# A graph layer's attention gather in three split products per head on Trainium2, with the low parts made on VectorE

## The chip, the cores and the metric

One core of a Trainium2 chip (trn2) runs the whole program. The metric is the device time of one execution in microseconds. PE is TensorE, PEld its weight loads, DVE VectorE, ACT ScalarE, POOL GpSimd, SP SyncE, which issues the loads. SBUF is the on-chip memory, PSUM the memory into which PE writes.

## The reference

Two graph layers over 4096 nodes with 128 features and one signed, weighted adjacency matrix `adj` (4096 x 4096, float32, few entries off zero). Cut to what matters:

```python
# layer 0, heads i = 0..2 of the attention; node_adj = edge_adj = adj without its diagonal
hW = h @ W
hp = (node_adj > 0) @ hW;  hm = (node_adj < 0) @ hW
e_plus  = leaky_relu(concat([hp, hm], 1) @ a, 0.2)[:, 0]
e_minus = leaky_relu(concat([hm, hp], 1) @ a, 0.2)[:, 0]
att = where(edge_adj > 0, e_plus[None, :], -9e15)
att = where(edge_adj < 0, e_minus[None, :], att)
att = softmax(att, axis=1)
edge_support += att * edge_adj @ hW          # mean over the three heads
# then two GRU cells: one on node_adj @ h, one on edge_support; x = layernorm(x + de * cell + dn * cell)
# layer 1
A = adj + I;  d = sum(A, 1) ** -0.5
x = layernorm(x + relu((d[:, None] * A * d[None, :]) @ (x @ W1.T)))
```

## The kernel before

The 4096 columns of the transposed matrix go in 8 chunks of 512 (`CHUNK`), and within a chunk in 32 tiles of 128 (`TILES`); four tiles are a group of 1 MB. All engines run in-order lists of their own, tied by semaphores written out by hand, and the order of the instructions in the source is their order on the engine.

**Stage one** (`score_phase`) computes neighbour sums and scores. [...] It also splits `x_rows` (x by rows, all 32 tiles) into `x_high` and `x_low`. `x_rows` itself is a tensor of the whole program. The loads come from `adj_t`, whose runs are one tile's 128 columns times 4 (2 KB).

**The attention stage** (`attention_phase`). A table of exponentials per head is built first, on a grid, and each row's largest score picks an entry (`choose`). Then for each tile m of the 256:

- `look(m)` (L997): PE multiplies the table by the chosen entries, 32 rows for each of three heads, into `ps_look` (three banks, one buffer).
- `weigh(m)` (L855): DVE multiplies `ps_look` by the adj tile, for all heads in one instruction of 1536 columns, into one of three buffers of `weighted`.
- `gather(m)` (L1006): PE multiplies x_rows by `weighted` in fp32, one product per head, summed over a chunk in three banks `ps_gathered`.

The masks of the next chunk run beside that: ACT takes signs of a group (`mask_group`, L692) and PE sums the table over them (`sum_group`, L980). ACT also sums the rows of adj (`sum_rows`, L699, 2048 columns a time), which the second layer wants. Once per chunk come the denominators: PE spreads a head's sum over 128 rows (L1016), ACT copies it to `inverse` (L712), DVE inverts it in four pieces (`invert`, L876), three heads, twelve pieces. In the next chunk DVE scales the gathered sums (`scale`, L887), and PE projects by `w` (`project`, L1023), summing the heads in one bank `ps_misc`, which ACT copies and stores (L719). The `misc_of_...` functions count who uses that bank in which order. SP loads adj in a ring of 11 groups from `adj_c` (8 KB runs, L576) and the rows in halves (L584). POOL clears the diagonal (L636).

**The cells and the second layer** (`update_phase`): first the two GRU cells run over 8 chunks, in split products, with DVE mixing the cells into `x_rows` (L1445) by the diagonal; then the second layer: per group ACT rounds (L1377), DVE makes low parts (L1408), PE does three products per tile (L1659 to L1661), loads from `adj_t` (L1229); per chunk eight small steps for its own rows (L1668) and for the output (L1645). Before the first cell, w is split, the low part by DVE (L1419).

Of the kernel before, what the change touches and what calls it, by code (L numbers as in the profile page):

```python
# [37 lines left out]
ROW_HALVES = 2  # L38
# [39 lines left out]
def score_phase(nc, io, dram, x_rows, flag):  # L78
# [7 lines left out]
    with ExitStack() as stack:  # L86
        sbuf, psum, semaphore = memory(nc, stack)
        RING = 4
        x_high = sbuf("p0_x_high", [P, TILES, H], F32R)
        x_low = sbuf("p0_x_low", [P, TILES, H], F32R)  # L90
# [10 lines left out]
        adj_t = sbuf("p0_adj_t", [P, RING, ROWS, GROUP, P])  # L101
        high = sbuf("p0_high", [P, RING, ROWS, GROUP, P], F32R)
        low = sbuf("p0_low", [P, 2, ROWS, GROUP, P], F32R)
        signs = sbuf("p0_signs", [P, RING, ROWS, GROUP, P], BF16)
        negative = sbuf("p0_negative", [P, 2, ROWS, GROUP, P], BF16)
# [56 lines left out]
        def _(sync):  # L162
# [8 lines left out]
            def load_chunk(c):  # L171

                for g in range(GROUPS):
                    slot = g % RING

                    wait(sync, parts_ready, GROUPS * c + g - RING + 1)
                    sync.dma_start(
                        adj_t[:, slot],
                        io["adj_t"][bass.ds(c * ROWS, ROWS), :, g * GROUP:(g + 1) * GROUP, :]
                        .rearrange("j p c r -> p j c r")).then_inc(in_adj[slot], 16)  # L180
# [179 lines left out]
        def _(pe):  # L360
# [23 lines left out]
            def chunk(c, half, former):  # L384
# [5 lines left out]
                for g in range(GROUPS):  # L390
                    slot = g % RING
                    pe.wait_ge(parts_ready, GROUPS * c + g + 1)
                    for k in range(GROUP):
                        t = g * GROUP + k
                        first, final = t == 0, t == TILES - 1
                        adj_high, adj_low = high[:, slot, :, k, :], low[:, g % 2, :, k, :]
# [5 lines left out]
                    for k in range(GROUP):  # L402
                        t = g * GROUP + k
                        first, final = t < 2, t >= TILES - 2
                        for kind, mask in ((NEG, negative[:, g % 2, :, k, :]), (SIGNED, signs[:, slot, :, k, :])):
# [17 lines left out]
def attention_phase(nc, io, dram, x_rows, flag):  # L423
# [5 lines left out]
    with ExitStack() as stack:  # L429
        sbuf, psum, semaphore = memory(nc, stack)  # L430
        ADJ = 11
        MASKS = 2
        HALVES = ROW_HALVES
        HALF_ROW = N // HALVES
        WEIGHTED = 3
# [4 lines left out]
        row_parts = sbuf("p1_row_parts", [P, HALVES, TILES])  # L440

        with ExitStack() as plain:
            place, _, _ = memory(nc, plain)
            any_rows = place("p1_any_rows", [P, N])
# [19 lines left out]
        spread = sbuf("p1_spread", [GRID_ROWS, HEADS, P])  # L464
# [5 lines left out]
        adj_t = sbuf("p1_adj_t", [P, ADJ, GROUP, CHUNK])  # L470
        mask = sbuf("p1_mask", [P, MASKS, GROUP, CHUNK], F32R)
# [4 lines left out]
        spare = sbuf("p1_spare", [P, HALF_ROW], BF16)  # L476
# [6 lines left out]
        weighted = sbuf("p1_weighted", [P, WEIGHTED, HEADS, CHUNK])  # L483
        stage = sbuf("p1_stage", [P, 2, HALF_ROW])
        inverse = sbuf("p1_inverse", [P, HEADS, CHUNK])
        gathered = sbuf("p1_gathered", [H, HEADS, CHUNK])

# [5 lines left out]
        in_const = semaphore("p1_in_const")  # L493
        in_any_rows = semaphore("p1_in_any_rows")
# [19 lines left out]
        in_adj = [semaphore(f"p1_in_adj{i}") for i in range(ADJ)]  # L514
# [20 lines left out]
        weighed = semaphore("p1_weighed")  # L535
        gathered_part = semaphore("p1_gathered_part")
        head_done = semaphore("p1_head_done")
        inverted = semaphore("p1_inverted")
        scaled = semaphore("p1_scaled")
# [4 lines left out]
        def misc_of_denominator(c, h):  # L544


            return 5 * c + 1 + h

        def misc_of_projection(c):
            return 5 * (c + 1) if c < CHUNKS - 1 else 5 * CHUNKS - 1  # L550

        def misc_of_choice(c):
            return 5 * c - 1 if c else 0
# [4 lines left out]
        def _(sync):  # L558
# [12 lines left out]
            def load_adj(n):  # L571

                c, g = divmod(n, GROUPS)
                if n >= ADJ:
                    sync.wait_ge(weighed, GROUP * (n - ADJ + 1))
                sync.dma_start(adj_t[:, n % ADJ], io["adj_c"][c, g]).then_inc(in_adj[n % ADJ], 16)  # L576

# [1215 lines left out]
```

## Time and profile before

| | us |
|---|---|
| median of 3 runs (lowest to highest) | 1614.09 (1608.64 to 1617.15) |
| the profiled execution | 1612.81 |
| its span | 1611.0 |
| PE busy in the span | 1476.2 (92%) |
| DVE busy | 1085.7 (67%) |
| ACT busy | 719.5 (45%) |
| POOL busy | 71.8 (4%) |

The span is that of the instructions; the execution's own time is 1.8 us longer. Busy time counts an engine's instructions, and the records of matmuls overlap, so their mean length is more than the distance from one to the next. In the timeline the first column is the start, the second the length of one instruction or of a merged row of several (x6). "[1.44 <-PE ...]" is the time the engine sat idle before it and what ended that. [...]

### The profile page before, as it was taken

What the parts mean: (1) busy time and instruction counts of PE and PEld (TensorE: products, weight loads), DVE (VectorE), ACT (ScalarE), POOL (GpSimd) and SP (SyncE); (2) the same over time, 40 slices, a digit from 0 to 9 for tenths busy, and PEclk for the clock granted to TensorE, in tenths of its full rate; (3) what the DMA queues carried; (4) which work ended last, traced back from release to release, by engine and by line L of the source; (5) the groups of instructions that cost most, each with busy time, mean ns of one, the idle gap of its engine ahead of it and who ended that gap; (6) DMA issues with size and microseconds to landing.
All of it is one profiled execution on the core that took longest, in us unless ns stands there. A gap on an engine that the chain in (4) does not pass through costs nothing. (4 is left out here: it accounts for less than half of the span.)

```text
span 1611.0 us, 14552 instructions
## 1 busy us (share of the span) xinstructions
PE 1476.2 (92%) x5312; PEld 771.8 (48%) x5312; DVE 1085.7 (67%) x1059; ACT 719.5 (45%) x610; POOL 71.8 (4%) x68
## 2 busy tenths in 40 slices
PE   6999999269999999999999999999999688489997
PEld 5655555134444444444444444444433266368776
DVE  4888888545656656656657557557556478988886
ACT  5989998172222232233133233223112155667664
POOL 0000000000000000000000000000000034120100
PEclk9999999679999999999999999999999899799999
DMA  8988886554433443334443344434121334399995
GB/s 283 288 269 270 268 273 227 171 228 157 157 147 121 157 163 151 138 135 157 157 160 119 148 160 157 157 126 186 60 80 57 102 99 141 114 307 353 335 336 177
DMA packets 102983, 293.61 MB, mean 182 GB/s; under 512 B 7068, under 2 KB 12540, under 8 KB 86316
## 3 DMA queue, kind: packets, MB, share of 16 engines
q1 hardware_dynamic: 99228, 286.42, 50.7%
q10 hardware_dynamic: 3696, 6.42, 1.1%
q8 instruction: 35, 0.57, 0.2%
q14 instruction: 24, 0.20, 0.0%
HBM read 286.40 MB, written 6.42 MB: 182 GB/s over the span
## 5 line engine op out<-in xcount | busy, mean ns | idle before, releaser
L1006 PE MATMUL p_ps_gathered<-p_weighted,x_rows 128*128 128x512 f32 x1536 | 722.5, 606 | 0.0
L855 DVE TENSOR_TENSOR p_weighted<-p_ps_look,p_adj_t 128x1536 f32<-128x1536 f32 x256 | 449.8, 1757 | 360.0 <-PE p_ps_look L997 360.0
L1006 PEld LDWEIGHTS p_ps_gathered<-p_weighted,x_rows 128*128 128x128 f32 x1536 | 275.6, 189 | 301.7 <-issue 294.7
L692 ACT ACTIVATE p_mask<-p_adj_t 128x2048 fp32r<-128x2048 f32 x64 | 121.3, 1904 | 158.4 <-PE p_ps_sums L980 135.8
L324 DVE TENSOR_TENSOR p_low<-p_adj_t,p_high 128x2048 fp32r<-128x2048 f32 x64 | 146.3, 2286 | 33.7 <-PE p_ps_masks L407 29.8
L1408 DVE TENSOR_TENSOR p_low<-p_adj_t,p_high 128x2048 fp32r<-128x2048 f32 x64 | 144.9, 2289 | 28.7 <-ACT p_high L1377 28.5
L997 PEld LDWEIGHTS p_ps_look<-p_chosen,p_table 32*128 32x128 f32 x768 | 48.1, 181 | 194.9 <-DVE p_weighted L855 105.4
L1377 ACT CAST p_high<-p_adj_t 128x2048 fp32r<-128x2048 f32 x63 | 120.0, 1911 | 36.5 <-DMA p_adj_t<-in_adj_t 35.2
L997 PE MATMUL p_ps_look<-p_chosen,p_table 32*128 32x512 f32 x768 | 129.1, 497 | 2.8 <-DVE p_weighted L855 2.0
L215 ACT CAST p_high<-p_adj_t 128x2048 fp32r<-128x2048 f32 x64 | 121.4, 1897 | 22.0 <-DVE p_scores L308 17.3
L712 ACT ACTIVATE p_inverse<-p_ps_misc,p_tiny 128x512 f32<-128x512 f32 x24 | 16.5, 688 | 256.0 <-PE p_ps_misc L1016 256.0
L1659 PE MATMUL p_gate<-p_high,p_scaled_high 128*128 128x512 f32 x256 | 103.6, 405 | 24.0 <-DVE p_low L1408 13.5
L699 ACT ACTIVATE p_spare<-p_stage 128x2048 bf16<-128x2048 f32 x64 | 121.6, 1900 | 8.4 <-DMA p_stage<-in_adj 4.9
L216 ACT ACTIVATE p_signs<-p_adj_t 128x2048 bf16<-128x2048 f32 x64 | 122.1, 1907 | 0.0
L397 PE MATMUL p_ps_sums<-p_high,p_x_high 128*128 128x512 f32 x256 | 108.7, 424 | 12.4 <-DVE p_negative L327 12.4
L398 PE MATMUL p_ps_sums<-p_low,p_x_high 128*128 128x512 f32 x256 | 101.6, 397 | 0.0
L399 PE MATMUL p_ps_sums<-p_high,p_x_low 128*128 128x512 f32 x256 | 101.5, 397 | 0.0
L1661 PE MATMUL p_gate<-p_high,p_scaled_low 128*128 128x512 f32 x256 | 100.8, 394 | 0.0
L1660 PE MATMUL p_gate<-p_low,p_scaled_high 128*128 128x512 f32 x256 | 100.8, 394 | 0.0
L876 DVE RECIPROCAL p_inverse<-p_inverse 128x128 f32<-128x128 f32 x96 | 90.5, 942 | 0.0
L980 PE MATMUL p_ps_sums<-p_mask,p_table_cols 128*96 128x512 f32 x256 | 77.0, 425 | 4.3 <-ACT p_mask L692 3.7
L397 PEld LDWEIGHTS p_ps_sums<-p_high,p_x_high 128*128 128x128 f32 x256 | 48.5, 189 | 55.3 <-DVE p_negative L327 29.0
(134 smaller groups left out, 1220.1 us busy)
## 6 DMA issues: line engine op xcount, KB each, us to landing
p_adj_t<-in_adj_t SPq DMA_DIRECT2D x128, 1024.0 KB, 5.7
p_adj_t<-in_adj_c SPq DMA_DIRECT2D x64, 1024.0 KB, 4.7
p_stage<-in_adj SPq DMA_DIRECT2D x64, 1024.0 KB, 6.9
p_diag<-in_diag_row ACTq DMA_DIRECT2D x8, 256.0 KB, 4.5
p_x_cols<-in_x_cols SPq DMA_DIRECT2D x1, 2048.0 KB, 7.9
neighbour_sums<-p_sums ACTq DMA_DIRECT2D x8, 256.0 KB, 4.2
edge_support<-p_support_t ACTq DMA_DIRECT2D x8, 256.0 KB, 3.8
p_inputs<-neighbour_sums SPq DMA_DIRECT2D x8, 256.0 KB, 2.9
```

The costliest lines, as they stand in the source:

```text
L215: nc.scalar.copy(high[:, slot], adj_t[:, slot]).then_inc(high_ready, 1)
L216: nc.scalar.activation(signs[:, slot], adj_t[:, slot], ACT.Sign).then_inc(signs_ready, 1)
L324: nc.vector.tensor_tensor(low[:, g % 2], adj_t[:, slot], high[:, slot].bitcast(F32), ALU.subtract)
L397: nc.tensor.matmul(ps_sums[half][:], x_high[:, t, :], adj_high, start=first, stop=False)
L692: nc.scalar.activation(mask[:, n % MASKS], adj_t[:, n % ADJ], ACT.Sign).then_inc(masked, 1)
L699: nc.scalar.activation(spare[:], stage[:, r % 2], ACT.Copy, accum_out=row_parts[:, half, t:t + 1]).then_inc(rows_summed, 1)
L855: nc.vector.tensor_tensor(weighted[:, m % WEIGHTED], ps_look[:], adj_t[:, n % ADJ, k].unsqueeze(1).broadcast_to([P, HEADS, CHUNK]), ALU.mu ...
L997: last = nc.tensor.matmul(ps_look[:, h], table[rows, t * P:(t + 1) * P], chosen[rows, c % 2], start=True, stop=True)
L1006: last = nc.tensor.matmul(ps_gathered[h][:], x_rows[:, t, :], weighted[:, m % WEIGHTED, h], start=t == 0, stop=t == LAST)
L1377: nc.scalar.copy(high[:, slot], adj_t[:, slot]).then_inc(high_ready, 1)
L1408: nc.vector.tensor_tensor(low[:, slot], adj_t[:, slot], high[:, slot].bitcast(F32), ALU.subtract).then_inc(low_ready, 1)
L1659: nc.tensor.matmul(bank, scaled_high[:, t, :], adj_high, start=t == 0, stop=False)
```

## The change

- **Gather.** `weighted` (two buffers instead of three) stays float32. ACT copies it to `weighted_high` (float32r, `high_part`), DVE subtracts the two to `weighted_low` (`low_parts`), one instruction each of 1536 columns for all heads. PE does three float32r products per head: high by x_high, high by x_low, low by x_high. `x_high` and `x_low` of stage one stay in memory for this, and `x_rows` is no longer kept: stage one and the GRU stage load it each for themselves.
- **Order.** PE looks two tiles ahead (`LEAD`); a look waits for the multiply before it. In a chunk's first and last tile the heads go one after another (1, 2, 0).
- **Denominators and projection by rows.** The denominators come as 128 rows by 4 by 3 numbers, in one bank, one small reciprocal per chunk. The gathered sums of a head are copied out unscaled (`take_head`, ACT or DVE), projected by rows, scaled by DVE in place; POOL adds the three heads in two steps, PE turns the sum, ACT stores it.
- **Ring.** adj comes in pairs of tiles (512 KB), 20 of them, with masks 18 ahead, on five semaphores; masks and mask sums go by pairs. The rows of adj are summed in quarters.
- **Layout.** Stage one and the second layer load from `adj_c` too, and their tiles are contiguous 512 columns.

The core of the diff:

```diff
-        adj_t = sbuf("p0_adj_t", [P, RING, ROWS, GROUP, P])
+        adj_t = sbuf("p0_adj_t", [P, RING, GROUP, CHUNK])
...
-                        io["adj_t"][bass.ds(c * ROWS, ROWS), :, g * GROUP:(g + 1) * GROUP, :]
-                        .rearrange("j p c r -> p j c r")).then_inc(in_adj[slot], 16)
+                        io["adj_c"][bass.ds(c, 1), g].rearrange("c p k r -> p (c k) r")).then_inc(in_adj[slot], 16)
...
-        ADJ = 11
+        PAIR = 2
+        ADJ = 20
+        SIGNALS = 5
+        AHEAD = 18
...
+            def add_two(c):
+                pool.wait_ge(misc_taken, misc_of_head(c, 1) + 1)
+                nc.gpsimd.tensor_tensor(added[:, 0].rearrange("p j h -> p (j h)"), gathered[:, 0],
+                                        gathered[:, 1], ALU.add).then_inc(two_added, 1)
...
+            def high_part(m):
+                act.wait_ge(weighed, m + 1)
+                if m >= LEAD:
+                    act.wait_ge(high_used, m - LEAD + 1)
+                    act.wait_ge(low_ready, vector_lows(m - LEAD + 1))
+                nc.scalar.copy(weighted_high[:, m % LEAD], weighted[:, m % LEAD]).then_inc(high_ready, 1)
...
             def weigh(m):
...
-                if m >= WEIGHTED:
-                    dve.wait_ge(gathered_part, m - WEIGHTED + 1)
+                if m >= LEAD:
+                    dve.wait_ge(high_ready, m - LEAD + 1)
+                    dve.wait_ge(low_ready, vector_lows(m - LEAD + 1))
                 dve.wait_ge(looked, m + 1)
...
+            def low_parts(m):
+                dve.wait_ge(high_ready, m + 1)
+                if m >= LEAD:
+                    dve.wait_ge(gathered_part, m - LEAD + 1)
+                nc.vector.tensor_tensor(weighted_low[:, m % LEAD], weighted[:, m % LEAD],
+                                        weighted_high[:, m % LEAD].bitcast(F32), ALU.subtract) \
+                  .then_inc(low_ready, HEADS)
...
                     weigh(m)
-                    if 10 <= t < 10 + HEADS * ROWS:
-                        invert(c, (t - 10) // ROWS, (t - 10) % ROWS)
+                    if m:
+                        low_parts(m - 1)
+                    if t == 1 and c:
+                        take_head(c - 1, 2)
+                    if t in (5, 7, 9) and c:
+                        scale(c - 1, (t - 5) // 2)
+                    if t == 20:
+                        invert(c)
+                    if t == LAST - 3 and c < CHUNKS - 1:
+                        find_above(c + 1)
+                        keep_within(c + 1)
...
             def gather(m):
                 c, t = divmod(m, TILES)
-                for h in range(HEADS):
...
+                    for h in range(HEADS):
+                        product(h, x_high, weighted_high, True, False)
+                    for h in range(HEADS):
+                        last = product(h, x_low, weighted_high, False, False)
+                    last.then_inc(high_used, 1)
+                    pe.wait_ge(low_ready, vector_lows(m + 1))
+                    for h in range(HEADS):
+                        last = product(h, x_high, weighted_low, False, True)
                 last.then_inc(gathered_part, 1)
...
                 for m in range(CHUNKS * TILES):
                     c, t = divmod(m, TILES)
+                    if m + LEAD < CHUNKS * TILES:
+                        look(m + LEAD)
+                    i = m // PAIR + AHEAD
+                    if t % PAIR == 0 and i < CHUNKS * PAIRS:
+                        sum_pair(i)
+                    if t == LAST - 3 and c < CHUNKS - 1:
                         choose(c + 1)
                     gather(m)
-                    if t == 2 and c:
-                        project(c - 1)
-                    if t in (7, 11, 15):
-                        denominator(c, (t - 7) // GROUP)
+                    if t in (2, 4, 6) and c:
+                        project(c - 1, t // 2 - 1)
+                    if t == 10 and c:
+                        turn_sum(c - 1)
+                    if t == 14:
+                        sum_denominators(c)
...
+            sync.dma_start(x_rows[:], io["x"].rearrange("(t p) h -> p t h", p=P)).then_inc(in_x_rows, 16)
...
+            dve.wait_ge(in_x_rows, 16)
             dve.wait_ge(w_high_ready, 1)
             nc.vector.tensor_tensor(w_low[:], w[:], w_high[:].bitcast(F32), ALU.subtract) \
```

## Rows read from the trace of the kernel before

**Rows 1.** The windows: stretch, length, busy us (count) by engine, clock, DMA share, GB/s.

```profile
40.00:280.00 240.00, 230.08 (x1226) 139.46 (x1225) 207.98 (x178) 217.25 (x126) 0.00 (x0) 1.00 0.84 268
...
328.00:330.00 2.00, 0.29 (x2) 0.29 (x3) 1.97 (x3) 1.34 (x2) 0.00 (x0) 0.50 0.99 410
...
340.00:342.00 2.00, 1.16 (x4) 0.57 (x4) 0.00 (x0) 2.00 (x3) 0.32 (x1) 1.00 0.99 410
...
573.00:688.00 115.00, 115.00 (x334) 47.39 (x333) 69.44 (x49) 33.41 (x29) 1.70 (x4) 1.00 0.39 149
...
1440.00:1460.00 20.00, 20.00 (x98) 16.86 (x97) 16.62 (x12) 13.83 (x13) 1.48 (x1) 1.00 1.02 359
```

**Rows 2.** The timeline: one tile of the attention loop.

```profile
1218.69 0.50 PE L997 MATMUL p_ps_look<-p_chosen,p_table 32*128 32x512 f32 x3
...
1219.12 2.84 PE L1006 MATMUL p_ps_gathered<-p_weighted,x_rows 128*128 128x512 f32 x6
1219.32 1.76 DVE L855 TENSOR_TENSOR p_weighted<-p_ps_look,p_adj_t 128x1536 f32<-128x1536 f32 x1 [0.59 <-PE p_ps_look L997]
...
1220.99 0.94 DVE L876 RECIPROCAL p_inverse<-p_inverse 128x128 f32<-128x128 f32 x1
...
1221.90 0.51 PE L997 MATMUL p_ps_look<-p_chosen,p_table 32*128 32x512 f32 x3
```

**Rows 3.** The timeline of PE in the second layer's products.

```profile
1450.07 0.39 PE L1659 MATMUL p_gate<-p_high,p_scaled_high 128*128 128x512 f32 x1
...
1454.60 0.39 PE L1661 MATMUL p_gate<-p_high,p_scaled_low 128*128 128x512 f32 x1
1454.83 1.05 PE L1645 MATMUL p_gate<-p_w,p_gathered 128*128 128x128 f32 x8
```

**Rows 4.** The groups by line and shape: busy us, mean ns, idle before.

```profile
L699 ACT ACTIVATION_READ_ACCUMULATOR p_spare<-p_stage 128x1 f32 x64 | 12.1, 189 | 0.0
L1293 ACT CAST p_inputs_high<-p_inputs 128x1536 fp32r<-128x1536 f32 x8 | 11.9, 1484 | 9.8 <-DMA p_inputs<-in_x_cols 9.8
...
L673 ACT ACTIVATE p_powers<-p_powers 96x1024 f32<-96x1024 f32 x4 | 4.2, 1057 | 21.7 <-DVE p_powers L829 21.7
```

**Rows 5.** The timeline where the attention loop begins.

```profile
348.68 0.69 DVE L863 TENSOR_SCALAR p_above<-p_ps_sums 96x512 bf16<-96x512 f32 x1 [16.57 <-PE p_ps_sums L980]
349.40 0.68 DVE L870 SCALAR_TENSOR_TENSOR p_within<-p_above,p_ps_sums 96x512 f32<-96x512 bf16 x1
...
351.31 1.76 DVE L855 TENSOR_TENSOR p_weighted<-p_ps_look,p_adj_t 128x1536 f32<-128x1536 f32 x1 [1.23 <-PE p_ps_look L997]
```

**Rows 6.** One line's and one tile's instructions: ns shortest/median/longest, first and last start.

```profile
L855 DVE TENSOR_TENSOR p_weighted<-p_ps_look,p_adj_t x256: 1744/1758/1759, 351.3 to 1261.0; 128x1536 f32<-128x1536 f32 x128
...
L1399 DVE TENSOR_TENSOR p_inputs_low<-p_inputs,p_inputs_high x8: 1744/1746/2850, 1279.9 to 1355.7; 128x1536 fp32r<-128x1536 f32 x8
```

**Rows 7.** The timeline of SP in the second layer: the stores it issues.

```profile
1448.68 0.41 SPq L1220 DMA_DIRECT2D out<-p_result  x1
...
1576.53 0.40 SPq L1220 DMA_DIRECT2D out<-p_result  x1
```

**Rows 8.** The timeline where the attention ends and the cells begin.

```profile
1261.00 1.76 DVE L855 TENSOR_TENSOR p_weighted<-p_ps_look,p_adj_t 128x1536 f32<-128x1536 f32 x1 [1.44 <-PE p_ps_look L997]
...
1270.51 0.34 ACTq L721 DMA_DIRECT2D edge_support<-p_support_t  x1
...
1280.06 0.43 SPq L1186 DMA_DIRECT2D p_inputs<-neighbour_sums  x1
...
1283.25 1.76 DVE L1419 TENSOR_TENSOR p_w_low<-p_w,p_w_high 128x1536 fp32r<-128x1536 f32 x1 [1.13 <-ACT p_w_high L1297]
```

**Rows 9.** The timeline in the cells: POOL and DVE side by side.

```profile
1300.08 1.64 POOL L1251 TENSOR_TENSOR p_change<-p_state,p_new 128x512 f32<-128x512 f32 x1 [2.84 <-ACT p_new L1314]
...
1300.49 2.85 DVE L1399 TENSOR_TENSOR p_inputs_low<-p_inputs,p_inputs_high 128x1536 fp32r<-128x1536 f32 x1
```

**Rows 10.** The page's DMA issues: count, size, us from issue to landing.

```profile
p_x_cols<-in_x_cols SPq DMA_DIRECT2D x1, 2048.0 KB, 7.9
```

## What the change does to the time, worked out ahead

> **What bounds the kernel now.** I read the windows by stage first, then the groups by line, then the timeline of single tiles. The attention stage is the largest: its loop over 256 tiles has its first multiply at 351.3 us [rows 5] and its last at 1261.0 [rows 8]. In it PE is busy in all 115 us of a chunk, DVE in 69 and ACT in 33 [rows 1], so PE bounds it. One tile shows why [rows 2]: from look to look 3.21 us, of which the three-head look takes 0.43 and the gather 2.78. Each fp32 product stands there as two records (x6 for three heads), and DVE's multiply, 1.76 us, is done long before its next look is there. Stage one has PE, ACT and DVE busy in 230, 217 and 208 of 240 us. The second layer has PE at 20 of 20 us with the DMA engines full, share 1.02 at 359 GB/s [rows 1]: two limits nearly level.
>
> **Gather, on PE.** In the second layer 20 float32r products of 128x512 start from 1450.07 to 1454.60, one each 0.227 us [rows 3]. Nine cost 2.04 us, plus the 0.22 us that the gather takes now beyond its six passes of 0.427 (2.78 less 2.56). The look stays at 0.43, and the mask sums, one per tile on average, at 0.23. PE then needs about 2.9 us per tile in place of 3.45; alone that would be 140 us less over 256 tiles.
>
> **Low parts, on DVE.** This term decides. DVE now does per tile the multiply and a subtract of 128x1536 with both inputs in SBUF. The instruction behind a multiply starts 1.67 us after it (1219.32 to 1220.99 [rows 2]): they overlap by 0.09. The subtract has the form of p_inputs_low, 1746 ns median [rows 6]. The next multiply waits for this very subtract on DVE's own semaphore, so it can't overlap; the two mask tests, tied in the same way, leave 0.03 us between them (348.68 + 0.69 to 349.40 [rows 5]). That makes 1.78, and 3.45 us per tile. It is more than PE's 2.9 and more than ACT's: one 1536-wide copy at 1.48, half a 1024-wide Sign (1.06, as the Exp of 1024) and half a row sum (1.06 + 0.19), 2.6 in all [rows 4]. So **DVE takes PE's place as the bound**, at PE's present pace.
>
> [...]
>
> Do the others reach DVE in time? With T the end of multiply m+1, look m+2 starts at T+0.06 and DVE can use it at T+0.69 (look to multiply 0.63 [rows 2]), while the subtract runs to T+1.7. PE's six high products end at T+2.4 in a tile with mask sums, the three low ones at T+3.1. A projection of one head (eight passes in 1.05 us, like L1645 [rows 3]) pushes PE to T+4.1 three times a chunk; the next look is then there at T+4.8, wanted at T+5.1. ACT's copy is ready at T+1.5, wanted at T+3.4. At a chunk's edge the heads are copied out by ACT, DVE, ACT while PE takes them in the order 1, 2, 0; I get PE free at T+7.3 and needed at T+7.5. The slack is thin, but no wait falls on DVE.
>
> Per chunk DVE also takes one head and does three scalings, two mask tests and one tiny reciprocal, in place of twelve reciprocals of 0.94 us that lay in its idle time [rows 2]. At 0.5 us net for each of 512 columns and 1.2 for the tests this is 3.3 us, seven times: 23 us.
>
> **Loop.** First multiply at 351.7 (masks in halves cost ACT 0.4 ahead of it), 255 x 3.45 = 880, plus 23, plus 1 for the first tiles, and 1.76 for the last multiply: 1257.5 us. Now it ends at 1261.0 + 1.76 = 1262.8. **The tail grows.** Now the store follows at 1270.51 [rows 8], 7.7 us after. Then: the last subtract ends at +3.4, the heads at +3.7 to 5.3, and behind them stands a chain over one psum bank: three times projection 0.95, scaling 0.7 and hand-overs (to +11.3), an addition on POOL (1.64 [rows 9]), the turn 0.75, the copy 0.6: 14.5. The store goes out at 1272.0. **POOL** now works beside DVE more often. A subtract of 2.85 us stands next to a POOL operation that began before it [rows 9], where 1.75 is usual; the multiply, one input of which is in PSUM, never exceeds 1.76 in 256 [rows 6]. The additions follow a scaling, run beside a multiply and end before the next subtract; the diagonal pieces fall anywhere. I take 2 us in all. Loop and tail end at 1274.0 against 1270.5: **+3.5 us**.
>
> **The cells** load x_rows again (2 MB), and DVE waits for it ahead of w_low (L1419). Its issue takes the place of the one at 1280.06, and 2 MB land in 7.9 us [rows 10], so at 1288.0; w_low starts at 1283.25 now [rows 8] and the first gates wait for it. **+4.7 us**, nothing hides it.
>
> **The second layer and the new layout.** The loads go from runs of 2 KB to 8 KB. The adj_t form fills the DMA engines at 359 GB/s, the adj_c form at 410 at a share of 0.99 [rows 1]. A chunk of 8.39 MB takes 25.6 us now (five chunks between the stores issued at 1448.68 and 1576.53 [rows 7]); at 410 GB/s its data need 20.5, and then PE binds: 96 x 0.227 plus two small steps of 0.9, 23.6. So 2.0 x 6 chunks = **-12.0 us**. Bounds: 0, if something other than the run length holds the rate, and 13.2, if the steps cost 0.8 as the one at 1454.60 to 1454.83 and its passes suggest [rows 3]. In stage one the same loads are ahead of ACT and PE already, and I take 0; half of the 10 us in which PE is idle there would be 5, and a cost below 0 has no reason. The pairs of the ring move the same bytes in DMAs of 512 KB; the ring loads 20 pairs ahead and masks read 18 ahead, so a load has three tiles, 10.3 us, against the 7.9 of 2 MB: 0.
>
> **Sum:** 3.5 + 4.7 - 12.0 = -3.8 on the profiled execution's 1612.8 us (span 1611.0; the median of the runs shown is 1614.1): **1609.0 us**. PE loses a sixth of its work and the time stays, since the low parts fill DVE to the same pace.
>
> **The rivals.** (a) *DVE's pace is worse*: neither instruction overlaps, 1.76 + 1.75 + twice 0.03, 3.57 us per tile. 0.12 x 256 = 31, giving 1640. For it: four waits now stand ahead of each multiply. Against: [rows 2]. It makes the kernel slower than before from 3.47 on, since 0.02 x 256 = 5 uses up what the sum leaves. Chance 0.2, with paces between. (b) *POOL holds DVE back*: each of four POOL steps per chunk delays a subtract by the 1.1 us of [rows 9]; 8 x 4 x 1.1 = 35, less my 2: 1642. Chance 0.06. [...] (c) *The change of layout doesn't do what it says*: 1609 + 12 = 1621. Chance 0.12. (d) *It also gives in stage one*: 1609 - 5 - 1.2 = 1603, and 1600 with POOL and the first tiles at nothing. Chance 0.24. (e) *The clock*: PE now rests 0.5 us in 3.45. [...] Against: at 340 us PE is busy 1.16 of 2 us at clock 1.0 [rows 1]. Chance 0.05. The forecast keeps 0.33.
>
> **How the numbers follow.** Range 1597 to 1641: (d) with its bounds below, (a) above. About 0.5% (8 us) is what can be told from no change against 1614.1, so faster ends at 1606 and slower begins at 1622. Faster: (d) and some of the forecast, 0.30. Same: the forecast and most of (c), 0.41. Slower: (a), (b), (e) and the rest of (c), 0.29.
>
> **What would show it.** Right: in the attention stage DVE busy over 0.97 and PE near 0.85 at clock 1.0, multiply to multiply 3.45 us, subtracts at 1.75; w_low waiting for x_rows; the second layer's chunks at 23.6 with a DMA share under 0.9. Wrong: DVE idle behind looks, subtracts over 2 us, or a chunk of the second layer still at 25.6.

## The result and the profile after

The changed kernel takes 1644.9 us (median, 1641.7 to 1653.0), the kernel before 1615.4 us (median, 1608.6 to 1617.2, with the runs added here). The ratio is 1.0202, 95% interval 1.016 to 1.0243: the change costs 29.5 us. I had forecast 1609.0, 3.8 us below the profiled execution of before, in a range of 1597 to 1641.

The profiled execution of the changed kernel took 1652.96 us (span 1651.2), the longest of its four. The page's groups, those of the attention loop:

```profile
L785 ACT CAST p_weighted_high<-p_weighted 128x1536 fp32r<-128x1536 f32 x256 | 379.3, 1482 | 297.8 <-DVE p_weighted L956 293.9
L956 DVE TENSOR_TENSOR p_weighted<-p_ps_look,p_adj_t 128x1536 f32<-128x1536 f32 x256 | 449.7, 1757 | 35.2 <-DVE p_weighted_low L964 21.2
L964 DVE TENSOR_TENSOR p_weighted_low<-p_weighted,p_weighted_high 128x1536 fp32r<-128x1536 f32 x256 | 448.2, 1751 | 0.0
L1127 PE MATMUL p_ps_gathered<-p_weighted_high,x_high 128*128 128x512 f32 x768 | 245.7, 421 | 0.6
L1116 PE MATMUL p_ps_look<-p_chosen,p_table 32*128 32x512 f32 x768 | 130.1, 500 | 124.5 <-DVE p_weighted L956 123.2
```

DVE's multiply (L956) and subtract (L964) last 1.757 and 1.751 us, as forecast. PE and ACT now wait for DVE: 123 us ahead of the looks, 294 us ahead of the high parts. DVE waits for neither, only for itself: 21.2 us ahead of the multiply, for its own subtract. The windows of one chunk of the loop, and those of stage one and the second layer (stretch, length, busy us with counts of PE, PEld, DVE, ACT, POOL, then granted clock as a share of full speed, DMA share, GB/s):

```profile
40.00:280.00 240.00, 230.05 (x1224) 139.26 (x1225) 207.89 (x178) 216.47 (x126) 0.00 (x0) 1.00 0.75 268
460.00:576.00 116.00, 102.66 (x453) 68.28 (x453) 111.96 (x72) 81.60 (x85) 7.24 (x6) 0.99 0.47 147
1500.00:1520.00 20.00, 18.53 (x89) 14.97 (x88) 16.62 (x21) 12.42 (x9) 2.12 (x1) 1.00 0.91 327
```

Against [rows 1], the loop has changed sides: DVE is busy 0.965 of it where it had 0.60, PE 0.885 where it had 1.0, and the clock is 0.99 where it had 1.00. The second layer moves its bytes no faster than before in this execution: 327 GB/s against 359 in the window of [rows 1]. The timeline of DVE at the end of the loop shows the pace:

```profile
1251.44 1.76 DVE L956 TENSOR_TENSOR p_weighted<-p_ps_look,p_adj_t 128x1536 f32<-128x1536 f32 x1 [0.20 <-DVE p_weighted_low L964]
1253.11 1.75 DVE L964 TENSOR_TENSOR p_weighted_low<-p_weighted,p_weighted_high 128x1536 fp32r<-128x1536 f32 x1
1254.95 1.76 DVE L956 TENSOR_TENSOR p_weighted<-p_ps_look,p_adj_t 128x1536 f32<-128x1536 f32 x1
1256.63 1.75 DVE L964 TENSOR_TENSOR p_weighted_low<-p_weighted,p_weighted_high 128x1536 fp32r<-128x1536 f32 x1
1258.58 1.76 DVE L956 TENSOR_TENSOR p_weighted<-p_ps_look,p_adj_t 128x1536 f32<-128x1536 f32 x1 [0.20 <-DVE p_weighted_low L964]
```

Multiply to subtract is 1.67 us, as in [rows 2]. Subtract to multiply is 1.84 (1253.11 to 1254.95) in odd tiles and 1.95 (1256.63 to 1258.58) in even ones, where I had 1.78. Two tiles take 7.14 us, one 3.57. Where the attention ends:

```profile
1283.92 1.76 DVE L956 TENSOR_TENSOR p_weighted<-p_ps_look,p_adj_t 128x1536 f32<-128x1536 f32 x1
...
1300.73 0.34 ACTq L813 DMA_DIRECT2D edge_support<-p_support_t  x1
...
1310.34 0.80 SPq L1363 DMA_DIRECT2D p_x_rows<-in_x  x1
1311.18 5.50 SPq L1345 DMA_DIRECT2D p_inputs<-neighbour_sums  x1
...
1320.53 1.76 DVE L1579 TENSOR_TENSOR p_w_low<-p_w,p_w_high 128x1536 fp32r<-128x1536 f32 x1 [8.47 <-DMA p_x_rows<-in_x]
```

Read at the same five marks (first and last multiply, last store of the attention, w_low, first store of a result), each kernel of this study gives the lengths below, in us. The third row, of a kernel told of further on, stands for all that share the code of their cells and second layer with the changed kernel.

| | first multiply at | loop | last multiply to store | store to w_low | w_low to first result | from there to the end |
|---|---|---|---|---|---|---|
| before [rows 5, 7, 8] | 351.3 | 909.7 | 9.5 | 12.7 | 165.4 | 162.3 |
| after | 354.4 | 929.5 | 16.8 | 19.8 | 166.3 | 164.3 |
| after, fewer waits | 356.7 | 905.8 | 16.8 | 19.7 | 166.1 | 155.7 |

The last column needs a word. Of the twelve kernels profiled here that have the new layout in the second layer, nine stand at 154.2 to 157.9 us, and three (after, and two told of below) at 161.6 to 164.6, each in the longest execution of its kernel. So the profiled execution of after carries some 9 us that its median doesn't: 40.2 us of difference between the spans, 29.5 between the medians.

### The profile page after: what moved, and what is told of

Same layout as the page of the kernel before. It is cut to its first block and busy times, and to the rows that moved or that the text cites. A ratio compares the mean times of both kernels' runs of the same rounds, so it can differ in the third digit from the quotient of the medians.

```text
span 1651.2 us, 18027 instructions
## 1 busy us (share of the span) xinstructions
PE 1376.2 (83%) x6272; PEld 937.1 (57%) x6272; DVE 1434.2 (87%) x1235; ACT 1106.3 (67%) x1058; POOL 108.7 (7%) x84
## 5 line engine op out<-in xcount | busy, mean ns | idle before, releaser
L785 ACT CAST p_weighted_high<-p_weighted 128x1536 fp32r<-128x1536 f32 x256 | 379.3, 1482 | 297.8 <-DVE p_weighted L956 293.9
L956 DVE TENSOR_TENSOR p_weighted<-p_ps_look,p_adj_t 128x1536 f32<-128x1536 f32 x256 | 449.7, 1757 | 35.2 <-DVE p_weighted_low L964 21.2
L964 DVE TENSOR_TENSOR p_weighted_low<-p_weighted,p_weighted_high 128x1536 fp32r<-128x1536 f32 x256 | 448.2, 1751 | 0.0
L1127 PE MATMUL p_ps_gathered<-p_weighted_high,x_high 128*128 128x512 f32 x768 | 245.7, 421 | 0.6
L1127 PE MATMUL p_ps_gathered<-p_weighted_low,x_high 128*128 128x512 f32 x768 | 229.6, 400 | 5.0 <-DVE p_weighted_low L964 4.7
L1127 PE MATMUL p_ps_gathered<-p_weighted_high,x_low 128*128 128x512 f32 x768 | 229.3, 400 | 0.0
L322 DVE TENSOR_TENSOR p_low<-p_adj_t,p_high 128x2048 fp32r<-128x2048 f32 x64 | 146.4, 2287 | 34.5 <-PE p_ps_masks L405 31.9
L1127 PEld LDWEIGHTS p_ps_gathered<-p_weighted_low,x_high 128*128 128x128 f32 x768 | 145.8, 190 | 47.0 <-DVE p_weighted_low L964 11.8
L1127 PEld LDWEIGHTS p_ps_gathered<-p_weighted_high,x_high 128*128 128x128 f32 x768 | 135.3, 190 | 62.9 <-issue 35.4
L1127 PEld LDWEIGHTS p_ps_gathered<-p_weighted_high,x_low 128*128 128x128 f32 x768 | 146.4, 191 | 35.0
L1536 ACT CAST p_high<-p_adj_t 128x2048 fp32r<-128x2048 f32 x63 | 119.6, 1910 | 37.4 <-DMA p_adj_t<-in_adj_c 36.6
L776 ACT ACTIVATE p_stage<-p_stage 128x1024 f32<-128x1024 f32 x128 | 134.9, 1054 | 0.0
L771 ACT ACTIVATE p_mask<-p_adj_t 128x1024 fp32r<-128x1024 f32 x128 | 133.9, 1055 | 1.5 <-PE p_ps_sums L1097 1.3
```

Of the source, the lines that this page charges most:

```text
L322: nc.vector.tensor_tensor(low[:, g % 2], adj_t[:, slot], high[:, slot].bitcast(F32), ALU.subtract)
L771: nc.scalar.activation(mask[:, i % MASKS], adj_t[:, i % ADJ], ACT.Sign).then_inc(masked, 1)
L776: nc.scalar.activation(stage[:, r % 2], stage[:, r % 2], ACT.Copy, accum_out=row_parts[:, part, t:t + 1]).then_inc(rows_summed, 1)
L785: nc.scalar.copy(weighted_high[:, m % LEAD], weighted[:, m % LEAD]).then_inc(high_ready, 1)
L956: nc.vector.tensor_tensor(weighted[:, m % LEAD], ps_look[:], adj_t[:, i % ADJ, k].unsqueeze(1).broadcast_to([P, HEADS, CHUNK]), ALU.mult). ...
L964: nc.vector.tensor_tensor(weighted_low[:, m % LEAD], weighted[:, m % LEAD], weighted_high[:, m % LEAD].bitcast(F32), ALU.subtract) \
```

## The experiments

**1. Fewer waits ahead of the multiply.** Its wait for high_ready goes (the subtract that low_ready counts has waited for it), and its wait for the adj pair stands ahead of the subtract, two tiles earlier.

```diff
-                if k == 0:
+                if m == 0:
                     wait_adj(dve, i)
                 if m >= LEAD:
-                    dve.wait_ge(high_ready, m - LEAD + 1)
                     dve.wait_ge(low_ready, vector_lows(m - LEAD + 1))
                 dve.wait_ge(looked, m + 1)
                 nc.vector.tensor_tensor(weighted[:, m % LEAD], ps_look[:], ...
+                if m % PAIR == 0 and m + 2 < CHUNKS * TILES:
+                    wait_adj(dve, (m + 2) // PAIR)
```

> The changed kernel, with DVE's multiply waiting for two things instead of three or four: its wait for high_ready is dropped (the wait for low_ready, of a subtract that itself waited for it, covers it) and the wait for the adj pair is made two tiles ahead, in front of the subtract. The wait for DVE's own last subtract stays. Theory A (each wait that stands behind that one on DVE's queue costs 0.06 to 0.1 us, so that subtract to multiply is 1.84 and 1.95 where I had 1.78): the step falls to about 1.78, a tile to 3.46 us, the kernel by 25 to 30 us, to about 1617. Rival B (the extra time is the handover of the subtract itself, whatever waits follow): less than 5 us.

Measured: 1621.0 us (1617.4 to 1626.0, ten runs), ratio to before 1.0041 (1.0026 to 1.0056), 24 us less than the changed kernel. Its timeline of DVE:

```profile
1250.35 1.75 DVE L965 TENSOR_TENSOR p_weighted_low<-p_weighted,p_weighted_high 128x1536 fp32r<-128x1536 f32 x1
1252.13 1.76 DVE L955 TENSOR_TENSOR p_weighted<-p_ps_look,p_adj_t 128x1536 f32<-128x1536 f32 x1
1253.81 1.75 DVE L965 TENSOR_TENSOR p_weighted_low<-p_weighted,p_weighted_high 128x1536 fp32r<-128x1536 f32 x1
1255.59 1.76 DVE L955 TENSOR_TENSOR p_weighted<-p_ps_look,p_adj_t 128x1536 f32<-128x1536 f32 x1
```

Subtract to multiply is 1.78 in 206 of the 211 tiles whose multiply comes straight after a subtract, a tile 3.46, the loop 905.8 us. These are the prediction's own figures. What it lacked lies in the waits ahead of the multiply; rival B is out.

**2. More waits, all of them met.**

```diff
-                if k == 0:
-                    wait_adj(dve, i)
+                wait_adj(dve, i)
                 if m >= LEAD:
                     dve.wait_ge(high_ready, m - LEAD + 1)
                     dve.wait_ge(low_ready, vector_lows(m - LEAD + 1))
+                if m >= LEAD:
+                    dve.wait_ge(setup_ready, 2)
+                    dve.wait_ge(in_grid, 48)
```

> The changed kernel with waits added in front of each multiply that are always met: the adj pair's in every tile, and two more in every tile for semaphores that reached their last value before the loop. Theory A: odd tiles get three waits more and even ones two, each 0.06 to 0.1 us, so 0.15 to 0.25 us per tile, 40 to 60 us more, about 1695. Rival B (waits that are met cost nothing; what costs is waiting for DVE's own last instruction): no change, within 5 us.

Measured: 1657.7 us (1657.0 to 1659.1), 12.7 us more than the changed kernel, a third at most of what a price per wait asks for.

```profile
1252.36 1.76 DVE L958 TENSOR_TENSOR p_weighted<-p_ps_look,p_adj_t 128x1536 f32<-128x1536 f32 x1 [0.19 <-issue]
1254.04 1.75 DVE L966 TENSOR_TENSOR p_weighted_low<-p_weighted,p_weighted_high 128x1536 fp32r<-128x1536 f32 x1
1255.97 1.76 DVE L958 TENSOR_TENSOR p_weighted<-p_ps_look,p_adj_t 128x1536 f32<-128x1536 f32 x1 [0.19 <-issue]
```

With six waits the step is 1.93 us, the median of 185 tiles (26 that wait for a diagonal too, with seven, have 2.03), no more than with four (1.95). So 2 waits give 1.78, 3 give 1.84, 4 and 6 give 1.93 to 1.95. The number isn't the cause: theory A falls in this form. What the even tiles of the changed kernel and the tiles here have in common shows in the wait instructions that stand in DVE's list ahead of a multiply. The timeline leaves them out; the trace has each under the line of a wait, as EVENT_SEMAPHORE. In the even tiles of the changed kernel there are two, L954 (21 ns at the median) and L955 (50 ns). Ahead of the multiply at 1258.58 both begin when the subtract has ended (1258.38), at 1258.42 and 1258.49. Here there are three. Ahead of the multiply at 1255.97 the first, L955, is long done, the second, L956, lasts to 0.05 us behind the subtract's end (1255.83, 1255.78), and L957 (50 ns) follows it. In both, two of them end between the subtract's end and the multiply's start.

**3. The same waits in another order.** The wait for low_ready is written first and nothing else is changed.

```diff
+                if m >= LEAD:
+                    dve.wait_ge(low_ready, vector_lows(m - LEAD + 1))
                 if k == 0:
                     wait_adj(dve, i)
                 if m >= LEAD:
                     dve.wait_ge(high_ready, m - LEAD + 1)
-                    dve.wait_ge(low_ready, vector_lows(m - LEAD + 1))
                 dve.wait_ge(looked, m + 1)
```

> The changed kernel with the same three or four waits in front of each multiply and only their order in the source changed: the wait for low_ready is written first in place of third. [...] Theory D (what costs is that the wait that ends last stands on an instruction ahead of the multiply, which must be let go before the multiply can be started): subtract to multiply 1.78 in all tiles as in the kernel with fewer waits, 1617 to 1622. Theory A (each wait that stands behind or beside it costs 0.06 to 0.1): no change, 1640 to 1645.

Measured: 1621.3 us (1620.4 to 1627.4), the same as with fewer waits, though three and four stand there as in the changed kernel.

```profile
1241.23 1.75 DVE L965 TENSOR_TENSOR p_weighted_low<-p_weighted,p_weighted_high 128x1536 fp32r<-128x1536 f32 x1
1243.01 1.76 DVE L957 TENSOR_TENSOR p_weighted<-p_ps_look,p_adj_t 128x1536 f32<-128x1536 f32 x1
1244.69 1.75 DVE L965 TENSOR_TENSOR p_weighted_low<-p_weighted,p_weighted_high 128x1536 fp32r<-128x1536 f32 x1
1246.47 1.76 DVE L957 TENSOR_TENSOR p_weighted<-p_ps_look,p_adj_t 128x1536 f32<-128x1536 f32 x1
```

1.78 again, so the order alone makes the difference. Here, as with fewer waits, the wait instructions are done before the subtract is: the one ahead of the multiply at 1243.01 (L956) ends at 1241.97, the subtract at 1242.98. The tiles whose multiply comes straight after a subtract, by place of the wait for DVE's own last subtract (low_ready) in the source and by the wait instructions that end between the subtract's end and the multiply's start:

| kernel, tiles | low_ready is written | wait instructions ending in between | subtract to multiply, us (median) |
|---|---|---|---|
| fewer waits, 206 tiles; low_ready first, 207 | first | none | 1.78 |
| after, 112 odd tiles | second | one (L955) | 1.84 |
| after, 99 even tiles | third, behind a diagonal's wait fourth | two (L954, L955) | 1.95 |
| more waits, 185 tiles | third | two (L956, L957) | 1.93 |
| more waits, 26 tiles with a diagonal's wait | fourth | three (L955 to L957) | 2.03 |

The step goes with the wait instructions that are still to end when the subtract has ended. The kernels agree, and give a price: 0.06 us for one, 0.15 to 0.17 for two, 0.25 for three. Which waits such an instruction holds isn't in the trace; that the late one is among them is read from when they end.

The mask tests of the changed kernel, untouched by these runs, show the same price. In the first chunk the second test has one wait, the trace has no wait instruction between the two, and the second starts 0.72 us after the first (351.48 to 352.20), which lasts 0.69: 0.03 between them, as in [rows 5]. In each of the seven later chunks it has two, and a wait instruction (L978, 21 ns) stands between them; in the last of these it begins 0.04 us after the first test's end, at 1160.27:

```profile
1159.55 0.68 DVE L972 TENSOR_SCALAR p_above<-p_ps_sums 96x512 bf16<-96x512 f32 x1
1160.33 0.68 DVE L979 SCALAR_TENSOR_TENSOR p_within<-p_above,p_ps_sums 96x512 f32<-96x512 bf16 x1
```

Here 0.10 us lie between them, 0.07 more.

**4. Three weighted buffers.** `weighted` gets a third slot, so the multiply waits for the subtract before the last one.

```diff
+        WEIGHTED = 3
-        weighted = sbuf("p1_weighted", [P, LEAD, HEADS, CHUNK])
+        weighted = sbuf("p1_weighted", [P, WEIGHTED, HEADS, CHUNK])
...
-                if m >= LEAD:
-                    dve.wait_ge(high_ready, m - LEAD + 1)
-                    dve.wait_ge(low_ready, vector_lows(m - LEAD + 1))
+                if m >= WEIGHTED:
+                    dve.wait_ge(high_ready, m - WEIGHTED + 1)
+                    dve.wait_ge(low_ready, vector_lows(m - WEIGHTED + 1))
```

> The changed kernel with three buffers for the weighted tiles instead of two, and nothing else: the multiply then waits for the subtract before the last one, which is long done when it comes to the wait, though it still stands behind as many waits. Theory C (what costs is that the multiply waits on DVE's own immediately preceding subtract; with an older one it overlaps its end as the subtract overlaps the multiply's, by about 0.09): subtract to multiply 1.66 to 1.70 us, a tile 3.35, 225 ns less in 256 tiles, 55 us less: about 1590. Theory A (the number of waits): no change, 1645. Between them, 1617, if both have a part.

Measured: 1596.2 us (1595.4 to 1599.7), ratio to before 0.9893 (0.9864 to 0.9922): 48.7 us less than the changed kernel, and 1.1% faster than before. The waits are as many as in the changed kernel, in the same order.

```profile
1228.99 1.75 DVE L957 TENSOR_TENSOR p_weighted<-p_ps_look,p_adj_t 128x1536 f32<-128x1536 f32 x1
1230.65 1.74 DVE L965 TENSOR_TENSOR p_weighted_low<-p_weighted,p_weighted_high 128x1536 fp32r<-128x1536 f32 x1
1232.32 1.75 DVE L957 TENSOR_TENSOR p_weighted<-p_ps_look,p_adj_t 128x1536 f32<-128x1536 f32 x1
1233.99 1.74 DVE L965 TENSOR_TENSOR p_weighted_low<-p_weighted,p_weighted_high 128x1536 fp32r<-128x1536 f32 x1
```

Each instruction now starts 1.66 to 1.67 us after the one before: a tile takes 3.33 us. The wait instructions ahead of the multiply are done by then: for the multiply at 1232.32 the last of them (L956) ends at 1231.39, and the subtract ahead of it at 1232.40. In the runs with two buffers, where the wait is for the instruction just ahead, the step is longer by the overlap, 1.78 less 1.66 or 0.12 us per tile, and then by the 0.06 to 0.25 of the wait instructions still to end.

**5. One head's low part on POOL.** On top of the three buffers: DVE subtracts heads 0 and 1, POOL head 2, with a semaphore `pool_low` that PE, ACT and DVE wait for.

```diff
-                nc.vector.tensor_tensor(weighted_low[:, m % LEAD], weighted[:, m % WEIGHTED], ...
+                nc.vector.tensor_tensor(weighted_low[:, m % LEAD, 0:2], weighted[:, m % WEIGHTED, 0:2], ...
...
+            def low_third(m):
+                pool.wait_ge(high_ready, m + 1)
+                if m >= LEAD:
+                    pool.wait_ge(gathered_part, m - LEAD + 1)
+                nc.gpsimd.tensor_tensor(weighted_low[:, m % LEAD, 2], weighted[:, m % WEIGHTED, 2],
+                                        weighted_high[:, m % LEAD, 2].bitcast(F32), ALU.subtract) \
+                  .then_inc(pool_low, 1)
```

> The kernel with three weighted buffers, and of every low part the third head's 512 columns on POOL in place of DVE (POOL's own semaphore, waited for by PE, ACT and DVE). If DVE's time per tile is the bound and POOL works beside it: DVE 1.67 for the multiply and about 1.19 for a subtract of 1024 columns, so 2.86 us, and PE's 2.9 us becomes the bound: 0.35 to 0.43 us less per tile than 3.33, 90 to 110 us less than 1596, about 1495. If the two share an access to SBUF, so that each 1.28 us of POOL is taken from DVE or waited out by POOL (as in the rival of my prediction): 3.3 to 3.9 us per tile, 1590 to 1740.

Measured: 1507.2 us (1505.8 to 1510.1), ratio to before 0.9331 (0.9309 to 0.9353). The loop takes 791.3 us, 3.10 per tile. The two low parts, one line each (ns shortest, median, longest), and then the windows of a chunk:

```profile
L977 DVE TENSOR_TENSOR p_weighted_low<-p_weighted,p_weighted_high x256: 1206/1216/2358, 359.7 to 1150.0; 128x1024 fp32r<-128x1024 f32 x128
...
L692 POOL TENSOR_TENSOR p_weighted_low<-p_weighted,p_weighted_high x256: 1282/1302/1831, 358.7 to 1150.0; 128x512 fp32r<-128x512 f32 x128
```

```profile
460.00:575.00 115.00, 113.38 (x526) 78.05 (x524) 111.12 (x82) 93.05 (x98) 53.89 (x43) 1.00 0.52 169
```

POOL works in the shadow of the multiply, with which 295 us of its work overlap, against 37 us with the subtracts. 227 of DVE's 256 subtracts keep to 1.3 us or less; the other 29, up to 2.36 us, each began while a POOL instruction was under way, as did 122 of the 227. PE is busy 113.4 of 115 us and bounds the loop again. I had 1495, 12 us less; the next run shows what PE's time lacked there.

**6. No low parts at all.** No subtract, and the third product reads the high part.

```diff
-                    if m:
-                        low_parts(m - 1)
...
-                        last = product(h, x_high, weighted_low, False, True)
+                        last = product(h, x_high, weighted_high, False, True)
```

> The changed kernel without the low parts on DVE: no subtract, and the third product of each head takes the high part again, so PE and ACT do all their work (left out: the low part of the weighted values, and with it its share of the sum). If DVE is the only bound of the changed loop, a tile falls to PE's 2.9 us (nine products at 0.227, the look 0.43, the mask sum 0.23, 0.22 between) and the loop to 750 us from 929: about 1465. If PE or ACT had its own hidden waits it stays above 3.1 us, over 1515.

Measured: 1497.4 us (two runs), the loop 778.8 us, 3.05 per tile, with PE busy 114.6 of 115 us:

```profile
460.00:575.00 115.00, 114.58 (x528) 78.59 (x528) 70.49 (x47) 95.04 (x101) 4.36 (x6) 1.00 0.53 173
```

I had 750. Over the loop PE also has 22.1 us of projections, 4.2 of turns of the sum, 7.6 of denominators and 2.7 of choices, 36.6 in all; and the mask sums, which I counted in all 256 tiles, run in seven chunks of the eight, 7.4 us less. That makes the 29 us. The prediction counted these steps only as pushes on the schedule and not in PE's time. It didn't matter as long as DVE was the bound, but it sets the floor: 779 us of loop for this form of the gather.

**7. x's rows loaded later.** The reload of x stands behind the second chunk's inputs, and DVE waits for it ahead of the first mix.

```diff
-            sync.dma_start(x_rows[:], ...).then_inc(in_x_rows, 16)
             load_inputs(1, 1)
             load_state(0, 0)
+            sync.dma_start(x_rows[:], ...).then_inc(in_x_rows, 16)
```

> The changed kernel with the reload of x's rows moved behind the loads of the second chunk's inputs and the first state, and waited for just before the first mix in place of ahead of the weights' low parts. The trace of the changed kernel has 19.80 us from the last store of the attention stage to w_low, where before had 12.74, and DVE idle for that transfer 8.5 us. If that transfer is the whole of it: 7 us less, 1638. If the second chunk's inputs or the weights come as late for another reason (the same queues): 0 to 3 us less.

Measured: 1639.9 us (1637.7 to 1641.6). From the store to w_low it takes 12.80 us, 7.0 less, and w_low to the first result stays at 166.3:

```profile
1312.11 0.80 SPq L1365 DMA_DIRECT2D p_x_rows<-in_x  x1
1312.95 6.54 SPq L1345 DMA_DIRECT2D p_inputs<-neighbour_sums  x1
```

```profile
1313.41 1.76 DVE L1578 TENSOR_TENSOR p_w_low<-p_w,p_w_high 128x1536 fp32r<-128x1536 f32 x1 [1.13 <-ACT p_w_high L1456]
```

By the medians it is 5.0 us, within the 11 us over which the changed kernel's runs spread. The next load's issue still takes 6.5 us behind this one on SP, but nobody waits for it now.

**8. The layout alone,** in the kernel before: both stages in one run, the second layer alone in another.

```diff
-                        io["adj_t"][bass.ds(c * ROWS, ROWS), :, g * GROUP:(g + 1) * GROUP, :]
-                        .rearrange("j p c r -> p j c r")).then_inc(in_adj[slot], 16)
+                        io["adj_c"][bass.ds(c, 1), g].rearrange("c p k r -> p (c k) r")).then_inc(in_adj[slot], 16)
```

> The kernel before with the layout of the adj groups alone: stage one and the second layer read adj_c, in runs of 8 KB in place of 2 KB, into plain tiles of groups; nothing else of the change. The prediction's step says that the second layer's chunk falls from 25.6 to 23.6 us with the transfer rate, 12 us in all: 1603. What the trace of the changed kernel says (chunks 26.1 us with runs of 8 KB, landing 7.2 us): the length of the runs isn't what limits it, 0 to 3 us more than before: 1615 to 1618.

> The kernel before with the adj_c layout in the second layer alone. With both stages on it the kernel was 6.8 us faster by the medians, though its profiled run, the slowest of ten, shows nothing of it. If the gain lies in the second layer, as the prediction has it (half its 12 us): 1607 to 1609, chunks of 24.3 us from the third on in place of 25.6. If it lies in stage one or is chance: 1613 to 1616.

Measured: 1607.8 us with both (1605.3 to 1614.1), ratio 0.9959 (0.9942 to 0.9976); 1609.5 us with the second layer alone (1604.3 to 1617.8), ratio 0.9961 (0.9947 to 0.9976). So the layout is worth 6.6 to 6.8 us, and by the medians all of it lies in the second layer (each of the two figures is known to within 3 us); the first expectation, which went by the changed kernel's trace, was wrong. The two profiled executions, 1614.1 and 1617.8, are the longest of their kernels and show little or nothing of it: theirs are the other two long last columns spoken of above. The second one's windows over the same five chunks as [rows 7], then the DMA view of 1452 to 1562 (the rate in 40 slices):

```profile
1451.42:1579.04 127.62, 121.54 (x571) 99.17 (x569) 106.03 (x116) 84.85 (x70) 9.92 (x5) 1.00 0.93 339
```

```profile
GB/s 319 401 299 360 331 378 337 360 360 337 372 411 343 360 250 340 256 420 259 380 430 429 417 396 191 298 390 301 381 313 289 390 357 277 167 357 343 310 372 346
```

Five chunks in 127.6 us, and the rate swings between 170 and 430.

**9. A ring of eight adj groups in the second layer** of the changed kernel; the four more lie over memory that the cells leave free.

```diff
-                    slot = g % RING
-                    wait(sync, low_ready, GROUPS * c + g - RING + 1)
+                    slot = g % DEEP
+                    wait(sync, low_ready, GROUPS * c + g - DEEP + 1)
+                    if isinstance(c, int) and c == 0 and g == RING:
+                        sync.wait_ge(moments_ready, 1)
                     sync.dma_start(
-                        adj_t[:, slot],
+                        adj_slots[slot],
```

> The changed kernel with a ring of eight adj groups in the second layer in place of four (the four more lie over memory that the cells leave free, so they are loaded from the end of the cells on); high and low parts keep four. If the second layer waits because a load is issued only after a low part three groups on (latency: landing 7.2 us, low part, issue): more loads in flight, chunks of 26.1 us fall to the 23.6 of my prediction, 15 us less in seven chunks, about 1630. If the rate of the memory is the limit (320 to 334 GB/s in this stage): landing takes longer in step with the loads in flight, and the chunks stay at 25 to 26: within 4 us of 1645.

Measured: 1643.2 us (1640.2 to 1644.0), 1.8 less than the changed kernel. Its windows over five chunks, and its rate in the DMA view of 1490 to 1600:

```profile
1486.38:1604.69 118.31, 118.31 (x564) 99.39 (x563) 105.41 (x116) 83.52 (x70) 7.20 (x5) 1.00 0.91 366
```

```profile
GB/s 426 426 423 426 420 423 316 100 284 429 429 420 420 417 426 238 217 414 426 426 429 429 426 378 23 313 426 429 426 417 429 426 256 143 384 426 429 429 426 414
```

The windows of the changed kernel over five chunks:

```profile
1486.83:1617.25 130.42, 121.95 (x568) 98.82 (x567) 106.05 (x116) 84.73 (x70) 9.97 (x5) 1.00 0.92 333
```

With eight loads ahead the DMA engines hold 420 to 429 GB/s between pauses (366 on average), and PE is busy in all of 118.31 us: 23.66 us a chunk, the prediction's 23.6 from PE's own work. So neither the memory nor the form of the runs forbids that pace. With a ring of four the same code swings: 130.4 us for five chunks here, 119.1 to 123.3 in the profiles of the seven other kernels that share it, for example in fewer waits:

```profile
1465.14:1586.47 121.33, 118.78 (x564) 99.23 (x563) 105.36 (x116) 84.10 (x70) 8.41 (x5) 1.00 0.95 357
```

That too few loads were under way in the slow ones is argued from the ring of eight; what made one execution slower than another isn't shown. In the total the deeper ring brings little: it has 155.3 us from the first result to the end, and fewer waits 155.7.

**10. All together:** three buffers, POOL's third, the rows later, the ring of eight.

> The version that the runs point to: three weighted buffers, one head's low part on POOL, x's rows reloaded later, and the ring of eight in the second layer. The parts lie in stages that follow each other, so the sums should add: 1507.2 with the first two, less 5 to 7 for the rows, less 0 to 3 for the ring: 1498 to 1502. If the earlier end of one only moves a wait to the next, 1507.

Measured: 1498.3 us (1496.6 to 1500.3, five runs), ratio to before 0.928 (0.9265 to 0.9294), 117.8 us less than before. The parts add up as expected: 8.9 us below POOL's third, and in the traces the stretch from the store to w_low is 7.0 us shorter.

## Why the prediction was wrong, step by step

- *What would bound the loop:* held. DVE took PE's place, no wait of DVE on looks or high parts worth a name (4.0 us on looks, in 6 tiles, and 0.4 on high parts), PE at 0.885, clock 0.99. Rival (e) is out.
- *Two durations and the first overlap:* held, 1.757 and 1.751 us, 1.67 from multiply to subtract.
- **The step that failed:** "the two mask tests, tied in the same way, leave 0.03 us between them. That makes 1.78". They aren't tied in the same way. Between the tests of [rows 5] the trace has no wait instruction; the multiply has three or four waits, and in the order in which they were written one or two wait instructions still ended after the subtract. 1.84 in 112 odd tiles and 1.95 in 99 even ones instead of 1.78, 0.057 and 0.168 us more by the medians, in the tiles whose multiply has no other DVE step between it and the subtract: 23.0 us. The loop took 929.5 us, against the prediction's 906.0 (1257.5 less 1.76 less 351.7, and 2 for POOL). With the waits reordered it took 906.0. That is 23.5 of the 33.3 us by which the forecast was off (29.5 measured, -3.8 forecast).
- *Rival (a)* gave this pace, 3.57, and 1640, 5 us under the result, at a chance of 0.2. It had the four waits as its reason, but its mechanism, that neither instruction overlaps the next, is not what happened: the multiply still overlapped the subtract by 0.09, and with three buffers every instruction starts 0.07 to 0.09 us before the last has ended. The figure met the result by accident.
- *POOL, rival (b):* out. The subtract's longest is 1.93 us in 256, and five are over 1.8; I took 2 us and can't see them. In this kernel it is POOL's time that grows: its diagonal pieces, 0.46 us at the median, take up to 2.03 where they begin beside a subtract, and its additions, which begin beside a multiply, keep to 1.29.
- *First multiply:* 0.4 us more forecast, 3.1 in the trace. Each pair of masks now costs ACT a call of its own. It was not tested by itself, and the layout in the second layer alone, with the code of before up to there, has the mark at 353.4: most of the 3.1 may be spread between executions. Among the kernels here the mark moves between 351 and 359.
- *Tail:* 14.5 from the end of the last multiply forecast, 15.05 measured.
- *Cells:* 4.7 forecast, 7.1 measured, and 7.0 shown by loading later. The mis-sized term is the transfer: it took the 7.9 us of [rows 10] as price, and this one took 10.2 (issued at 1310.34, w_low at 1320.53).
- *Second layer:* 12.0 gained forecast, 6.6 to 6.8 measured. Right in place and sign, and stage one gave nothing that the medians show, so rival (d) is out and (c) too. The size was off: the term takes all chunks from 25.6 us to PE's 23.6, and with the ring of four they came to 23.8 to 26.1. That is not the whole of it, since the ring of eight, with its chunks at 23.66, takes only 1.8 us off the changed kernel; where the rest of the 5.3 us went stays open.

Summed: 2.7 + 23.5 + 0.6 + 2.4 + 5.3 = 34.5 us, against the 33.3.

## What to carry to other kernels

Where an engine is the bound and alternates two long instructions, give the tile between them one buffer more, so that none waits for its own engine's last instruction; here that was worth 0.24 us of 3.57 per tile. Where such a wait has to stay, write it first; here that took the step from 1.84 and 1.95 us to 1.78. And before moving work to the second-busiest engine, add up the whole of what the idle one could take: a third of the subtract on POOL took the kernel with three buffers from 1% below before to 7% below it.

## What the runs showed that I had not expected

- The order in which waits are written changes the time of a kernel by 1.4% (1644.9 to 1621.3) with nothing else changed.
- POOL subtracted 512 columns in every tile beside a DVE that was 0.97 busy, and took 1.30 us for it, against 1.29 for its additions in the changed kernel. Where one of its instructions had begun ahead of a subtract, the subtract took over 1.3 us in 29 of 151 cases, up to 2.36 in place of 1.22, and its own second addition (2.29 us at the median there) grew as well.
- With eight loads of 1 MB ahead five chunks of the second layer take 118.3 us in both kernels that have them, at up to 429 GB/s; with four they take 119.1 to 130.4, though the bytes are the same.
